# One perceiver layer: the opening's loads and turns on one queue, high halves copied by VectorE

**Profiler page.** How to read it: one execution, slowest core, us unless ns; L and a number is a source line. 1 busy time by engine, 2 the same in 40 slices (tenths; PEclk the granted TensorE clock), 3 DMA queues, 4 the chain that set the end, 5 groups by cost and what they waited for, 6 DMA issues and landing times.

```text
span 1003.9 us, 21161 instructions
## 1 busy us (share of the span) xinstructions
PE 955.6 (95%) x7840; PEld 698.3 (70%) x7840; DVE 759.0 (76%) x1025; ACT 769.9 (77%) x1385; POOL 346.4 (35%) x315
## 2 busy tenths in 40 slices
PE   5797999999999999999999999999998999889997
PEld 2355777777878787878787878787886656445553
DVE  4477998888787888888888888878788456655664
ACT  2686999999899999999899999989995334534452
POOL 1345544444444443434343443444440003500000
PEclk8899999999999999999999999999998999999999
DMA  8970100000000000000000000000046250028772
GB/s 289 248 175 22 42 3 12 1 10 10 0 10 0 10 0 10 5 5 10 0 10 0 10 0 10 10 1 12 1 157 217 65 182 1 1 57 250 221 231 53
DMA packets 80507, 59.20 MB, mean 59 GB/s; under 512 B 51600, under 2 KB 68240, under 8 KB 80464
## 3 DMA queue, kind: packets, MB, share of 16 engines
q1 hardware_dynamic: 77728, 52.59, 19.1%
q10 hardware_dynamic: 2736, 6.03, 1.9%
HBM read 43.66 MB, written 0.52 MB: 44 GB/s over the span
## 4 chain that ended last, share of the span: by engine, by line
PE 78%; ACT 6%; DVE 5%; DMA 4%; issue 3%; POOL 2%; SPq 0%; POOLq 0%; ACTq 0%; DVEq 0%
PE bank L1412 10%; PE bank L1415 10%; PE bank L1414 10%; PE bank L1273 7%; PE bank L1275 7%; PE bank L1274 7%; PE bank L1378 5%; PE bank L1380 5%; PE bank L1379 5%; DMA ctxT<-ctx_lo 2%; PE bank L1359 2%; PE bank L1323 2%; ACT scores L798 1%; PE bank L1621 1%; PE bank L1623 1%
## 5 line engine op out<-in xcount | busy, mean ns | idle before, releaser
L643 POOL TENSOR_TENSOR ksq<-ksq 128x512 f16<-128x512 f32 x128 | 161.4, 1261 | 389.3 <-ACT ksq L757 389.3
L1412 PE MATMUL bank<-ctx_hi,p 128*128 128x257 f16 x1024 | 282.1, 275 | 4.3 <-DVE p L1054 4.0
L1415 PE MATMUL bank<-ctx_hi,p 128*128 128x257 f16 x1024 | 280.1, 274 | 0.0
L1414 PE MATMUL bank<-ctx_lo,p 128*128 128x256 f16 x1024 | 278.5, 272 | 0.0
L798 ACT ACTIVATE scores<-bank,r_key 128x256 f32<-128x256 f32 x512 | 201.8, 492 | 0.7 <-issue 0.7
L1029 DVE SCALAR_TENSOR_TENSOR k<-bank,k 128x512 f16<-128x512 f32 x128 | 88.3, 690 | 118.3 <-ACT k L766 118.2
L1054 DVE TENSOR_TENSOR p<-scores,p 128x1024 f16<-128x1024 f32 x128 | 155.7, 1216 | 2.6 <-ACT p L784 2.5
L1046 DVE TENSOR_TENSOR scores<-scores,maxrow 128x1024 f32<-128x1024 f32 x128 | 157.2, 1228 | 0.6
L651 POOL TENSOR_TENSOR r_key<-norm,half_neg 128x4 f32<-128x4 f32 x128 | 152.6, 1192 | 12.1 <-DVE norm L1023 11.3
L814 ACT ACTIVATE scores<-scores 128x1024 f32<-128x1024 f32 x128 | 138.3, 1080 | 13.6 <-DVE scores L1046 11.7
L1378 PE MATMUL bank<-q,k 128*128 (+1 forms) x512 | 139.6, 273 | 1.6 <-ACT scores L798 1.6
(11 more groups left out here) (175 smaller groups left out, 1487.6 us busy)
## 6 DMA issues: line engine op xcount, KB each, us to landing
gu_raw<-in_L_ffn_w_gate_dram SPq DMA_DIRECT2D x8, 704.0 KB, 5.3
gu_raw<-in_L_ffn_w_up_dram SPq DMA_DIRECT2D x8, 704.0 KB, 6.4
wo_x<-in_L_xattn_Wo_dram SPq DMA_DIRECT2D x1, 4096.0 KB, 14.2
wd_raw<-in_L_ffn_w_down_dram SPq DMA_DIRECT2D x8, 512.0 KB, 7.1
wv<-in_L_xattn_Wq_dram ACTq DMA_DIRECT2D x2, 1024.0 KB, 8.1
ctx32b<-in_ctx_dram ACTq DMA_DIRECT2D x4, 512.0 KB, 10.4
ctx32a<-in_ctx_dram SPq DMA_DIRECT2D x3, 512.0 KB, 9.6
wd_raw<-in_L_ffn_w_down_dram SPq DMA_DIRECT2D x8, 192.0 KB, 7.4
```

Of the source, the lines that this page charges most:

```text
L643: pool.tensor_tensor(out=ksq16[:, a, 1, :], in0=ksq[:, :], in1=ksq16[:, a, 0, :], op=ALU.subtract).then_inc(s.sq_lo, 1)
L1412: mm(dst[:, 0:CD + 1], p16[:, a, 0, kt, cols], ctx_hi[:, tile, 0:CD + 1], start=j == 0 and kt == 0, stop=False)
L1414: mm(dst[:, 0:CD], p16[:, a, 0, kt, cols], ctx_lo[:, tile, :], start=False, stop=False)
L1415: last = mm(dst[:, 0:CD + 1], p16[:, a, 1, kt, cols], ctx_hi[:, tile, 0:CD + 1], start=False, stop=j == NCH - 1 and kt == PER - 1)
```

**Starting point.**

| what | value |
|---|---|
| median of three runs | 1008.86 us (1003.86 to 1011.76) |
| profiled execution, its own time | 1005.65 us |
| its span | 1003.9 us |
| PE busy | 955.6 us (95%) |
| ScalarE (ACT) busy | 769.9 us (77%) |
| VectorE (DVE) busy | 759.0 us (76%) |
| GpSimd (POOL) busy | 346.4 us (35%) |
| DMA, 40 slices of 25.1 us, first five, in tenths | 8 9 7 0 1 |

**Task.**

```python
q = (hidden_states @ Wq).reshape(B, Sq, H, D)          # 256 x 512 @ 512 x 2048
k = (encoder_hidden_states @ Wk).reshape(B, Skv, H, D) # 4096 x 256 @ 256 x 2048
v = (encoder_hidden_states @ Wv).reshape(B, Skv, H, D)
q = rmsnorm(q, gq)
k = rmsnorm(k, gk)
scores = jnp.einsum('bqhd,bkhd->bhqk', q, k) * scale
attn = jax.nn.softmax(scores, axis=-1)
out = jnp.einsum('bhqk,bkhd->bqhd', attn, v)
...
return out @ Wo
```

**Patch.** All loads of the context and of the query weights that ScalarE's queue issued are issued by SyncE's queue, between the turns, in the order in which they are used. The eight DMA copies of the high halves become eight VectorE copies, with one semaphore that counts them. The first key weight piece after the initial one is split in step 4, the other two in steps 6 and 8, the value pieces around them; the last two key pieces are staged in the room of context chunks 4 and 5.

```diff
@@ -77,7 +77,6 @@
         self.gains_in = sem("gains_in")
         self.ctx_in = [sem(f"ctx_in{c}") for c in range(NCH)]
         self.ctx_turned = [sem(f"ctx_turned{c}") for c in range(NCH)]
-        self.ctx_kept = [sem(f"ctx_kept{c}") for c in range(NCH)]
         self.wq_in = [sem(f"wq_in{g}") for g in range(4)]
         self.wq_in0b = sem("wq_in0b")
         self.wk_in = [sem(f"wk_in{g}") for g in range(len(WK_COLS))]
@@ -118,6 +117,7 @@
         self.c_hi = sem("c_hi")
         self.c_lo = sem("c_lo")
+        self.c_kept = sem("c_kept")
         self.k_psum = sem("k_psum")
         self.k_sq = sem("k_sq")
@@ -378,8 +378,9 @@
             if kind == "wv":
                 return wv_stage[g % 2]
             lo, hi = WK_COLS[g]
-            at = {0: 0, 1: 512, 2: 0, 3: 1024}[g]
-            room = wk_stage[:, :, :].rearrange("p a n -> p (a n)")[:, at:at + KC * (hi - lo)]
+            if g >= 2:
+                return ctx32b[:, g - 2, :].rearrange("p (k n) -> p k n", k=KC)
+            room = wk_stage[:, :, :].rearrange("p a n -> p (a n)")[:, g * 512:g * 512 + KC * (hi - lo)]
             return room.rearrange("p (k n) -> p k n", k=KC)
         def arrived(kind, g):
@@ -405,10 +406,10 @@
         Q_SCALE = {-2: 0, 2: 1, 5: 2, 8: 3}
         Q_TURN = {-1: 0, 3: 1, 6: 2, 9: 3}
         C_HI = {-2: 3, -1: 4, 0: 5, 1: 6, 2: 7}
-        W_SPLIT = {0: (("wk", 1),), 4: (("wk", 2),), 5: (("wk", 3),), 6: (("wv", 0),), 8: (("wv", 1),),
-                   10: (("wv", 2),), 11: (("wv", 3),), 12: (("wv", 4),), 13: (("wv", 5),),
-                   14: (("wv", 6),), 15: (("wv", 7),)}
-        W_ORDER = [("wk", g) for g in range(len(WK_COLS))] + [("wv", g) for g in range(WV_PIECES)]
+        W_SPLIT = {4: (("wk", 1),), 5: (("wv", 0),), 6: (("wk", 2),), 8: (("wk", 3),), 10: (("wv", 1),),
+                   11: (("wv", 2),), 12: (("wv", 3),), 13: (("wv", 4),), 14: (("wv", 5),),
+                   15: (("wv", 6), ("wv", 7))}
+        W_ORDER = [("wk", 0)] + [what for n in sorted(W_SPLIT) for what in W_SPLIT[n]]
         def in_loops(eng, step, lo_peel, hi_peel, last):
@@ -495,11 +496,6 @@
                 sp.wait_ge(s.c_lo, c + 1)
                 turn(c, 1, lo_rows(c))
-            def keep_hi(c):
-
-                sp.dma_start(ctx_hi[:, c * PER:(c + 1) * PER, 0:CD], hi_stage[c].rearrange("p (t c) -> p t c", t=PER)
-                             ).then_inc(s.ctx_kept[c], 16)
-
             sp.dma_start(wq_first[:, 0:2, :], wq_v[:, 0:2, 0:DM]).then_inc(s.wq_in[0], 16)
             sp.dma_start(wq_first[:, 2:CT, :], wq_v[:, 2:CT, 0:DM]).then_inc(s.wq_in0b, 16)
             load_ctx(sp, 0)
@@ -507,28 +503,27 @@
             load_ctx(sp, 1)
             load_ctx(sp, 2)
             turn_both(0)
+            load_ctx(sp, 3)
             turn_both(1)
-            keep_hi(0)
+            load_wq(sp, 1)
             turn_both(2)
-            keep_hi(1)
+            load_ctx(sp, 4)
+            turn_both(3)
+            load_ctx(sp, 5)
+            turn_both(4)
+            load_wq(sp, 2)
+            load_ctx(sp, 6)
+            turn_both(5)
+            load_ctx(sp, 7)
             load_wk(sp, 1)
-            turn_both(3)
-            keep_hi(2)
-            turn_both(4)
-            keep_hi(3)
-            turn_both(5)
-            keep_hi(4)
             turn_both(6)
-            keep_hi(5)
-            sp.wait_ge(s.w_lo, 2)
+            load_wq(sp, 3)
+            turn_both(7)
             load_wk(sp, 2)
             load_wk(sp, 3)
-            turn_both(7)
-            keep_hi(6)
-            keep_hi(7)
             for g in range(WV_PIECES):
                 if g < 2:
-                    sp.wait_ge(s.ctx_kept[2 + g], 16)
+                    sp.wait_ge(s.c_kept, 3 + g)
                     sp.wait_ge(s.ctx_turned[2 + g], 32)
                 else:
                     sp.wait_ge(s.w_lo, W_ORDER.index(("wv", g - 2)) + 1)
@@ -727,16 +722,10 @@
             act.dma_start(ggT[:, 0:1], gq.rearrange("(p a) -> p a", a=1)).then_inc(s.gains_in, 16)
             act.dma_start(ggT[:, 1:2], gk.rearrange("(p a) -> p a", a=1)).then_inc(s.gains_in, 16)
             c_hi(0)
-            load_ctx(act, 3)
-            load_wq(act, 1)
             w_hi("wk", 0)
             c_hi(1)
-            load_ctx(act, 4)
-            load_ctx(act, 5)
             q_raw(0)
             c_hi(2)
-            load_ctx(act, 6)
-            load_ctx(act, 7)
             q_raw(1)
             q_square(0)
@@ -778,9 +767,6 @@
                     act.wait_ge(s.p_full, v + 1)
                     if not isinstance(base, int) or v >= 2:
                         act.wait_ge(s.pv_done, v - 1)
-                    if opening(base) and v == 1:
-                        act.wait_ge(s.ctx_kept[4], 16)
-                        act.wait_ge(s.ctx_kept[5], 16)
                     act_.activation(p16[:, a, 0, :, :], scores[:, slot, :, :], ACT.Copy).then_inc(s.p_hi, 1)
                 if active(base, i, 0):
@@ -790,7 +776,7 @@
                     if not isinstance(base, int) or n >= SLOTS:
                         act.wait_ge(s.p_lo, n - SLOTS + 1)
                     if opening(base) and n in (5, 6):
-                        act.wait_ge(s.ctx_kept[n + 1], 16)
+                        act.wait_ge(s.c_kept, n + 2)
                     for b in range(2):
                         act.wait_ge(s.s_psum, n * 2 + b + 1)
                         for k in range(2):
@@ -800,8 +786,6 @@
                 if opening(base):
                     for what in W_SPLIT.get(n, ()):
                         w_hi(*what)
-                    if n in (-1, 0):
-                        load_wq(act, n + 3)
                     if n in Q_BLOCK:
                         q_raw(Q_BLOCK[n])
                     if n in Q_TURN:
@@ -998,6 +982,11 @@
                 dve.wait_ge(s.c_hi, c + 1)
                 vec.tensor_tensor(lo_rows(c), ctx32(c), hi_stage[c], ALU.subtract).then_inc(s.c_lo, 1)
+            def c_keep(c):
+
+                vec.tensor_copy(ctx_hi[:, c * PER:(c + 1) * PER, 0:CD], hi_stage[c].rearrange("p (t c) -> p t c", t=PER)
+                                ).then_inc(s.c_kept, 1)
+
             dve.wait_ge(s.gains_in, 32)
             vec.tensor_tensor(ggT[:, 2:3], ggT[:, 0:1], ggT[:, 1:2], ALU.mult).then_inc(s.gain_full, 1)
             c_lo(0)
@@ -1005,6 +994,8 @@
             c_lo(1)
             c_lo(2)
             q_sums(0)
+            for c in range(3):
+                c_keep(c)
             def step(base, hb, i):
                 n = base + i
@@ -1032,6 +1023,7 @@
                 if opening(base):
                     if n in C_HI:
                         c_lo(C_HI[n])
+                        c_keep(C_HI[n])
                 if i % NCH == 1 and active(base, i, -2):
                     h = hb + i // NCH - 1
@@ -1070,8 +1062,9 @@
                     j, slot = i % NCH, i % SLOTS
                     if j:
                         if opening(base) and n == 1:
-                            dve.wait_ge(s.ctx_kept[0], 16)
-                            dve.wait_ge(s.ctx_kept[1], 16)
+                            dve.wait_ge(s.c_kept, 2)
+                            dve.wait_ge(s.ctx_turned[0], 32)
+                            dve.wait_ge(s.ctx_turned[1], 32)
                         dve.wait_ge(s.s_kept, (n + 1) * PER)
                         first = scores[:, slot - 1, :, :] if j == 1 else runmax[:, :, :]
                         vec.tensor_tensor(runmax[:, :, :], first, scores[:, slot, :, :], ALU.max
@@ -1338,7 +1331,7 @@
                     if due(n + 1):
                         pe.wait_ge(s.k_lo, n + 1)
                     if opening(base) and n in (-2, SLOTS - 2):
-                        pe.wait_ge(s.w_lo, 1 if n < 0 else len(WK_COLS))
+                        pe.wait_ge(s.w_lo, 1 if n < 0 else W_ORDER.index(("wk", 3)) + 1)
                     if opening(base) and n + 2 < NCH:
                         pe.wait_ge(s.ctx_turned[n + 2], 32)
                     tiles = slice(j * PER, (j + 1) * PER)
@@ -1398,8 +1391,7 @@
                     a, j = (i - PV_LAG) % 2, (i - PV_LAG) % NCH
                     pe.wait_ge(s.p_lo, v + 1)
                     if opening(base) and v == 0:
-                        for c in range(NCH):
-                            pe.wait_ge(s.ctx_kept[c], 16)
+                        pe.wait_ge(s.c_kept, NCH)
                         pe.wait_ge(s.q_lo, XH // 2)
                     for t in range(QT):
                         cols = slice(t * P, (t + 1) * P)
```

**Effect.** Faster: a run takes 0.53% less time than it did.

| kernel | median us | lowest to highest | runs |
|---|---|---|---|
| before | 1005.99 | 1002.6 to 1019.6 | 17 |
| after | 1000.92 | 998.58 to 1004.5 | 17 |

The ratio after to before is 0.9947, with a 95% interval of 0.9931 to 0.9964: the change gains 0.53%, that is 5.3 us of 1006, and between 3.6 and 6.9 us. The 1008.86 us that stood for the kernel before was the median of its first three runs.

What follows compares the result with a forecast made beforehand. It took the opening to be bound by transfers, ScalarE and later TensorE being busy afterwards. A gain of 9 us less 1 for later splits, with up to 1 from the clock, made about 9: 1000 us, range 992 to 1007.

Steps and rivals of the forecast that it cites:

- stay within 1%: Whole kernel: the time after the change lies within 1% of the time before, chance 0.58.
- The first key product 9 to 11 us earlier: Opening, TensorE: first chunk's turns land near 17 us against 28, so its key product starts 9 to 11 us earlier.
- 2.5 us of that not kept by the next steps: Opening, steps after the first key product: some 2.5 us of its earlier start may be lost again.
- The fifth chunk's product at 42 us, 8 to 9 us early: Opening, TensorE: the fifth chunk's key product goes at about 42 us against 50.71, a gain of 8 to 9 us.
- ScalarE's wait for chunk 6: Opening, ScalarE: 10.2 MB lie ahead of chunk 6, landed near 40 us; keys in that step stand behind it.
- The eight VectorE copies cost nothing: Opening, VectorE: eight copies of perhaps 1 us each, in steps where it is busy 13.69 of 20 us; nothing counts.
- 1 us back for the later splits: Stretch that ScalarE fills: splitting key pieces later puts one more value piece there, giving back about 1 us.
- Up to 1 us from the clock: Opening, TensorE: up to 1 us gained from a granted clock that stood at 0.68 in the second window.
- What the opening saves reaches the end: From about 100 us on: DMA engines nearly idle, ScalarE and later TensorE busy, so the opening's whole saving should last.
- A slower outcome through ScalarE waiting for its next chunk: Opening: the single queue keeps ScalarE waiting at each step; early start and 4 us more lost, 1013 us.

**Why the prediction was right in its range, and wrong in its sum.**

The measured 1000.92 us is all but the 1000 predicted, but the gain predicted was about 9 us and the gain measured is 5.3 (3.6 to 6.9): the first median of the kernel before, 1008.86 us, was 2.9 us above that of its 17 runs. That the time came within 1 us is luck, as this and a gain forecast too large by 3.7 us nearly cancel. That it would stay within 1% was held the likeliest case, and came.

Some words first. The context comes in eight chunks, each split into a high and a low half. ScalarE makes the high half by rounding the chunk, VectorE the low half by subtracting. A turn is the DMA transpose of a half, and the key product of a chunk needs both of its turns. Steps are counted from -2, one for each head and chunk; the loop covers most of them.

The main cause of the measured gain is the load order together with the copies off the DMA queue: in a line with the turns, the loads no longer delay them (the first turn's last half took 3.27 us in place of 13.87, the first key product starts 10.7 us earlier), and without 2.1 MB of high-half transfers in that line the chunks behind arrive early enough to keep 3.7 us of it: ScalarE stood 4.4 us for chunks, against 10.8 us with those transfers put back. With the DMA copies put back into the new order, the first product was as early (17.45 us), but the lead in the loop was 0.36 us and the ratio to before 0.9989 (0.997 to 1.0008). With VectorE's copies put into the old order the kernel was 0.49% slower (0.25 to 0.73%), and with two of ScalarE's query weight loads put in line besides, 0.38% faster (0.14 to 0.62%), though its first product started only at 27.50 us.

In the points below the lead is how much earlier ScalarE's first square of a step's keys starts than in the kernel before.

- **The first key product 9 to 11 us earlier.** Right: 28.13 to 17.46 us. The prediction took it from the bytes ahead of the first turn and the rate of the queue. What lay behind it is that loads from ScalarE's queue ran beside the turn. The Trainium skill, page "DMA: Bandwidth & Descriptors", section "Queues, rings and completion order", says that each DMA engine takes packets in turn from the queues that have work for it. By that rule a turn shares the engines with whatever the other queue has in flight; the traces agree in direction, with 13.87 us beside the other queue's loads and 3.27 us without.
- **2.5 us of that not kept by the next steps.** About right for the first of them alone: the lead falls by 3.0 us from step -2 to -1, where TensorE waits 2.67 us for chunk 1's turn, behind the load of chunk 3. By step 1 it has fallen by 7.2 us.
- **The fifth chunk's product at 42 us, 8 to 9 us early.** This is the step that failed. The product came at 43.61 us, 7.1 us early, but it doesn't set the pace: the scores behind it waited for ScalarE until 46.64 us, and ScalarE's lead in that stretch is 4.7 to 5.1 us. The wait of 2.23 us that the kernel before shows ahead of this product was hidden in the same way, but for 0.4 us: in the kernel with two query loads in line, where that wait is gone, the lead grows from 0.75 to 1.19 us in this step. And the prediction looked at the wrong chunk. It priced ScalarE's wait for chunk 6; ScalarE never waited for that one, but stood 4.39 us for chunk 4 two steps before, with the high half of chunk 1's keys and of the first queries in line behind. From step -1 to step 1 the lead falls by 4.2 us, from 8.93 to 4.70. Of this 3.3 us are gone when the first scores start: TensorE waits 2.61 us for the queries behind ScalarE's wait, and 1.20 us for query weights. The other 0.9 us go behind them, where TensorE was granted 0.66 of its clock (35 to 40 us, against 1.00 before). With the rounding of the next chunk, and VectorE's work on it, moved behind the step's other work, the lead at step 1 was 7.21 us in place of 4.70 and in the loop 5.38 in place of 3.68, and the kernel took 0.9916 of the time before (0.9896 to 0.9935). So of the 3.7 us that the gain fell short, 1.7 lay there by the leads and about 3 by the ratios, which were measured in separate comparisons and have intervals that just touch.
- **The eight VectorE copies cost nothing.** Nearly right, and they are cheaper than the 1 us put down: 0.42 us each, save one of 1.40, which ran beside a GpSimd instruction. One of them, chunk 4's, stood on VectorE just ahead of the low half of the first queries, for which the first scores waited: about 0.3 us of that wait is its own. The Trainium skill, page "VectorE: DVE Perf Modes", section "The perf-mode tier table", lets a two-byte copy within SBUF run at four elements a cycle and a `tensor_tensor` with an fp32 operand at one. The trace agrees in direction, with 0.42 us for the copy and 1.22 us for the subtraction over as many elements.
- **1 us back for the later splits.** Fits, but is not shown apart: the lead falls by 0.67 us between steps 12 and 20, behind step 15, which splits two value pieces. With the DMA copies put back, the splits still late, it falls by 0.61 us there. With the splits in their old steps it falls by 0.04 us in the kernel with two query loads in line, but by 0.86 us with VectorE's copies alone, and by 1.34 us with late splits and the rounding behind. No run moved the splits by themselves.
- **Up to 1 us from the clock.** Not kept. The six matmuls of the first key product took 1.5 us, where they took 2.7 at the lower clock before, but the granted clock fell again to 0.66 from 35 to 40 us, and the first scores with the projection behind them took 6.42 us, where they took 4.90 before.
- **What the opening saves reaches the end.** Right for the loop, where the lead stays within 0.01 us from step 17 to step 117. In this trace 0.5 us is lost behind the loop (3.20 us from step 122 on).
- **A slower outcome through ScalarE waiting for its next chunk.** The mechanism was named and was real, at one step instead of each; it cost part of the lead (2.5 us at step 1, by the kernel with the rounding behind) and not the whole.

What stays open: the leads of single traces are smaller than the ratios say (3.7 against 5.3 us for the change, 5.4 against 8.5 for the kernel with the rounding behind). Each trace is one execution; the one with the rounding behind was the slowest of its seven (1004.39 us against a median of 999.01), and had the granted clock at 0.81 from 860 to 870 us. The traced execution of the kernel before was one of the faster ones (1005.65 us, against a median of 1007.8 us in the 23 runs beside the experiments), and those 23 runs show a median granted clock of 0.986 over the whole kernel, against 0.993 in the 17 runs of the change and 0.991 in the 7 with the rounding behind. Where in the kernel the typical execution gains the rest was not traced.

**What to carry to other kernels.**

When a wait for a transfer heads the chain of waits, price the next waits of every engine that works in order. Here a load that came in time for its own use was late for what stood behind it in that engine's program (4.39 us), so put the work that waits for loads last. Put loads that aren't urgent behind the urgent transfers on the same queue, and not on a second queue beside them. Judge a transfer taken away together with what moves into its place.

**What the runs showed of the hardware.**

- DMA transposes of 256 KB took 3.1 to 7.1 us from issue to landing in line with the loads (the change), and three of them took about 12 us beside 1 MB loads of a second queue (the copies alone). With 2.1 MB less to move, the DMA engines moved 169 GB/s from 35 to 50 us where they had moved 276, at a higher share of busy time (1.21 against 1.09), and the kernel was slower. With those two loads taken off the second queue the turns took 4.6 and 4.8 us again. In the kernel before the same loads ran beside the turns as well, with the high-half copies between them, and the same turns took 9.6 and 6.2 us; why they suffered less was not settled.
- The loop is exact: 5.587 us a step on average, from 155.44 us at step 20 to 658.23 at step 110 before, and from 151.76 to 654.54 after, the same in both to 0.01 us.
- TensorE's granted clock decided 1.3 us at one step: after the same idle time of 2.43 us it was granted 0.50 of its clock in the kernel before (95.0 to 97.5 us), and 1.00 in the kernel with two query loads in line, and ScalarE's wait behind it was 1.86 us and 0.60 us.
- A VectorE copy of 128x1024 two-byte values took 0.42 us, but 1.38 to 1.40 us when it ran beside a GpSimd instruction that had begun shortly before it: once in the change and four times with the rounding behind.
- Between steps 118 and 119, in the code behind the loop, the traces of the change and of the kernel with the rounding behind lose about 2 us of lead (3.72 to 1.89 us, and 5.42 to 3.45), of which 1.3 us come back within four steps. ScalarE stands 1.79 and 1.93 us there, for nothing that the trace shows. The other traces have no such gap, and its cause is open.
